# Three chunks of lead in a normalised spectral layer, and MLP tiles that span both images, on one core

## The edit

The diff does four things. In layer 1 `centre` runs `AHEAD` = 3 chunks ahead instead of one. An MLP tile is four image rows of both images (partitions are image and column, the four rows lie beside one another), and its loads and stores are two transfers of 64 partitions each. The first tile's last 96 channels are copied from the unit that still lies in SBUF, its other channels are loaded ahead of the last unit's stores, and its statistics stand between the last residual additions; at the other end the last tile's first 96 channels are copied from the MLP's result into layer 2's first unit. The start loads the constants in three pieces, and the second weights later; weights are staged on 128 partitions instead of 113. The buffers `mth` and `mtl` are split by tile parity, so that those of tile 0 lie elsewhere than the last unit.

```diff
-(C_D1, C_ID, C_D2, C_D2A, C_D2B, C_D5, C_D5H, C_D6) = [P * n for n in range(8)]
+AHEAD = 3
+C_D1, C_D2, C_D2A, C_D2B, C_SIGN = [P * n for n in range(5)]
+C_ID, C_D5, C_D5H, C_D6, C_COLS = [C_SIGN + SIGNS + P * n for n in range(5)]
...
-            mth = sb("mth", [P, 2, KC, TOKENS], F32R)
+            mth = [None, sb("mth1", [P, KC, TOKENS], F32R)]
+            mtl = [None, sb("mtl1", [P, KC, TOKENS], F32R)]
...
-            mtl = sb("mtl", [P, 2, KC, TOKENS], F32R)
+            mth[0] = sb("mth0", [P, KC, TOKENS], F32R)
+            mtl[0] = sb("mtl0", [P, KC, TOKENS], F32R)
...
-        def tile_view(a, n):
-            return a.rearrange("b (n j p) c -> p (b n) j c", p=P, j=4)[:, bass.ds(n, 1)].rearrange("p o j c -> p (o j) c")
+        def tile_view(a, b, n):
+            return a[b].rearrange("(n j w) c -> w n j c", w=SIDE, j=4)[:, bass.ds(n, 1)].rearrange("w o j c -> w (o j) c")
...
-                sp.dma_start(wstage[0:ROWS, unit % 2, :, :],
+                sp.dma_start(wstage[:, unit % 2, :, :],
...
+            def load_tile(r, n):
+                for b in range(BATCH):
+                    sp.dma_start(xm[b * SIDE:(b + 1) * SIDE, r], tile_view(after[1], b, n)).then_inc(m_loaded[r], 16)
...
+                    if unit == 2 * PAIRS - 1 and part == 1:
+                        sp.wait_ge(stored[buffer_of(unit)], LOADS * uses_before(unit) + 2 * 16 * BATCH)
+                        load_tile(1, 1)
...
                     if unit == 2 * PAIRS - 1:
+                        for n in range(PAIRS, 2 * PAIRS - 1):
+                            wait_stored(n)
+                        for b in range(BATCH):
+                            sp.dma_start(xm[b * SIDE:(b + 1) * SIDE, 0, :, 0:CHANNELS - PAIR],
+                                         tile_view(after[1], b, 0)[:, :, 0:CHANNELS - PAIR]).then_inc(m_loaded[0], 16)
                         sp.wait_ge(f2_done, groups_before(2 * BLOCKS))
                         sp.dma_start(w2raw[:, :].rearrange("p (k n) -> p k n", k=HC),
...
-                wait_stored(2 * PAIRS - 2)
                 wait_stored(2 * PAIRS - 1)
-                for r in range(2):
-                    sp.dma_start(xm[:, r], tile_view(after[1], r)).then_inc(m_loaded[r], 16)
-                sp.dma_start(b2row[:, :], b2.partition_broadcast(P)).then_inc(s_wts, 16)
...
                         if last and r == 1:
-                            for n in range(2):
-                                sp.wait_ge(m_stored[n], 16 * (TILES // 2 - 1))
-                            for b in range(BATCH):
-                                for part in range(PARTS if b == 0 else PARTS - 1):
-                                    load_rows(2 * PAIRS, b, part)
+                            sp.wait_ge(m_stored[0], 16 * BATCH * TILES // 2)
+                            sp.wait_ge(m_stored[1], 16 * BATCH * (TILES // 2 - 1))
+                            for part in range(PARTS):
+                                for b in range(BATCH):
+                                    load_rows(2 * PAIRS, b, part, PART_ROWS - (4 if part == PARTS - 1 else 0))
...
-                load_rows(2 * PAIRS, 1, PARTS - 1)
+                sp.wait_ge(tail_copied, 1)
-            sp.dma_start(const[:, 0:C_ID], consts[:, 0:C_ID]).then_inc(s_first, 16)
+            sp.dma_start(const[:, 0:C_D2], consts[:, 0:C_D2]).then_inc(s_first, 16)
             for n in range(2):
                 sp.dma_start(xs[0][n * SIDE:(n + 1) * SIDE, :, 0:BLOCK], image(x, n, 0, SIDE, 0)[:, :, 0:BLOCK]
                              ).then_inc(x_first, 16)
-            sp.dma_start(const[:, C_ID:], consts[:, C_ID:]).then_inc(s_const, 16)
+            sp.dma_start(const[:, C_D2:C_ID], consts[:, C_D2:C_ID]).then_inc(s_second, 16)
             load_weights(0)
-            load_weights(1)
             for n in range(2):
                 sp.dma_start(xs[0][n * SIDE:(n + 1) * SIDE, :, BLOCK:PAIR], image(x, n, 0, SIDE, 0)[:, :, BLOCK:PAIR]
                              ).then_inc(x_loaded[0], 16 * PARTS)
+            sp.dma_start(const[:, C_ID:], consts[:, C_ID:]).then_inc(s_const, 16)
             load_unit(1)
+            load_weights(1)
             load_unit(2)
...
# ScalarE, ahead of the MLP's tiles and behind them
+                act.wait_ge(res_ready, ROWCHUNKS * (2 * BLOCKS - 1) + 1)
+                act.activation(xm[:, 0, :, CHANNELS - PAIR:], xs[buffer_of(2 * PAIRS - 1)][:, 0:4, :],
+                               ACT.Copy).then_inc(head_copied, 1)
                 act.wait_ge(w2_loaded, 16)
-                for n in range(HC):
+                for n in range(HC // 2):
+                    split_second(n)
                 for k in range(KC):
                     turn(0, 0, k)
+                for n in range(HC // 2, HC):
+                    split_second(n)
                 iterate(act, TILES // 2, body)
+                act.wait_ge(om_ready, 4 * TILES)
+                act.activation(xs[buffer_of(2 * PAIRS)][:, SIDE - 4:, :], om[:, 1, :, 0:PAIR],
+                               ACT.Copy).then_inc(tail_copied, 1)
...
# VectorE
                 if norm:
-                    centre(CHUNKS)
+                    for n in range(CHUNKS, CHUNKS + AHEAD):
+                        centre(n)
...
-                            n = CHUNKS * (g + 1 - first) + L.f1_at.index(t) + 1
+                            n = CHUNKS * (g + 1 - first) + L.f1_at.index(t) + AHEAD
...
                 for k in range(ROWCHUNKS):
                     f6(g, k)
+                    if norm and k == 2:
+                        dve.wait_ge(head_copied, 1)
+                        statistics(0, 0)
+                if norm:
+                    normalise(0, 0)
...
             def split_input(r, i, k):
+                if r == 1 and k == 0 and first_of(i):
+                    dve.wait_ge(stored[buffer_of(2 * PAIRS - 1)], LOADS * (uses_before(2 * PAIRS - 1) + 1))
...
# GpSimd
+                        if unit == 2 * PAIRS:
+                            pool.wait_ge(tail_copied, 1)
                         pool.wait_ge(x_loaded[buffer_of(unit)], LOADS * (uses_before(unit) + 1))
...
                     if g == 0:
-                        pool.wait_ge(s_const, 16)
+                        pool.wait_ge(s_second, 16)
                         weights(0)
+                    if g == 1:
                         weights(1)
```

More of the change, by code:

```diff
@@ L38 @@
 RING = CHUNKS
+AHEAD = 3
 STATS = PAIRS + 1
-(C_D1, C_ID, C_D2, C_D2A, C_D2B, C_D5, C_D5H, C_D6) = [P * n for n in range(8)]
-C_SIGN = 8 * P
-C_COLS = C_SIGN + 5
+SIGNS = 5
+C_D1, C_D2, C_D2A, C_D2B, C_SIGN = [P * n for n in range(5)]
+C_ID, C_D5, C_D5H, C_D6, C_COLS = [C_SIGN + SIGNS + P * n for n in range(5)]
 ROWS = ONE_ROW + 1
@@ L212, in build @@
         TURN_BANKS, MM1_BANKS, MM2_BANKS = (6, 7), (4, 5), (0, 1, 2, 3)
-        s_first, s_const, s_wts = sem("s_first"), sem("s_const"), sem("s_wts")
+        s_first, s_second, s_const, s_wts = sem("s_first"), sem("s_second"), sem("s_const"), sem("s_wts")
         x_loaded = [sem(f"x_loaded{n}") for n in range(3)]
@@ L234, in build @@
         xh_ready, skip_ready = sem("xh_ready"), sem("skip_ready")
+        head_copied, tail_copied = sem("head_copied"), sem("tail_copied")
         turned, mt_ready, mt_high, mt_low = sem("turned"), sem("mt_ready"), sem("mt_high"), sem("mt_low")
@@ L274, in load_weights, with load_rows @@
                     sp.wait_ge(w_ready, W_STEPS * (unit - 1))
-                sp.dma_start(wstage[0:ROWS, unit % 2, :, :],
+                sp.dma_start(wstage[:, unit % 2, :, :],
                              spectral[layer].rearrange("(g k) p n -> p g k n", k=2)[:, i]
                              ).then_inc(w_loaded[unit % 2], 16)
-            def load_rows(unit, b, part):
-                sp.dma_start(xs[buffer_of(unit)][b * SIDE:(b + 1) * SIDE, part * PART_ROWS:(part + 1) * PART_ROWS, :],
-                             image(layer_in[unit // PAIRS], b, part * PART_ROWS, PART_ROWS, unit)
+            def load_rows(unit, b, part, rows=PART_ROWS):
+                first = part * PART_ROWS
+                sp.dma_start(xs[buffer_of(unit)][b * SIDE:(b + 1) * SIDE, first:first + rows, :],
+                             image(layer_in[unit // PAIRS], b, first, rows, unit)
                              ).then_inc(x_loaded[buffer_of(unit)], 16)
+            def load_tile(r, n):
+                for b in range(BATCH):
+                    sp.dma_start(xm[b * SIDE:(b + 1) * SIDE, r], tile_view(after[1], b, n)).then_inc(m_loaded[r], 16)
             def load_unit(unit):
@@ L325, in units @@
                                      w1.rearrange("(k p) n -> p k n", p=P)).then_inc(w1_loaded, 16)
+                        sp.dma_start(b2row[:, :], b2.partition_broadcast(P)).then_inc(s_wts, 16)
                     elif unit + 3 < last:
@@ L342, in body @@
                         if last and r == 1:
-                            for n in range(2):
-                                sp.wait_ge(m_stored[n], 16 * (TILES // 2 - 1))
```

(58 more changed lines are left out.)

## The computation

```python
def spectral(x, act, shrink):
    f = rfft2(x)                                  # over the 64 x 64 tokens
    o = act(f @ w1 + b1)                          # complex, 8 blocks of 48 channels
    o = o @ w2 + b2
    return irfft2(shrink(o)) 

x = spectral(x, relu, softshrink) + x             # layer 0
h = spectral(layer_norm(x), gelu, none) + x       # layer 1
m = layer_norm(h)                                 # over 384 channels of a token
x = gelu(m @ mlp_w1 + mlp_b1) @ mlp_w2 + mlp_b2 + h   # hidden width 1536
x = spectral(x, relu, softshrink) + x             # layer 2
x = spectral(x, relu, softshrink) + x             # layer 3
```

## The kernel as it stood

| what | before |
|---|---|
| median of 3 runs (lowest to highest) | 2245.77 us (2243.95 to 2249.59) |
| profiled execution's own time | 2253.02 us |
| its span in the trace | 2251.2 us |
| mean granted TensorE clock | 0.969 |
| TensorE matmul busy | 2075.1 us (92%) |
| VectorE, ScalarE, GpSimd busy | 926.7, 874.0, 428.5 us |
| DMA | 141.55 MB, mean 63 GB/s |

### Profiler output for the unedited kernel

The page is one execution under the profiler, slowest core; times in us unless marked ns, Lnnn a source line. Parts: engine busy times, 40 slices in busy tenths (PEclk is TensorE's granted clock), DMA queues, the critical chain, the costliest instruction groups (busy, mean ns, idle before and its releaser), DMA issues.

```text
span 2251.2 us, 76581 instructions
## 1 busy us (share of the span) xinstructions
PE 2075.1 (92%) x35424; PEld 1781.8 (79%) x35424; DVE 926.7 (41%) x1814; ACT 874.0 (39%) x1468; POOL 428.5 (19%) x425
## 2 busy tenths in 40 slices
PE   3999996788899699999999999999799999999997
PEld 2787873677776599999999999999688788878885
DVE  0354657545554333333333333332234333433443
ACT  1544445333333233333333333333344444444442
POOL 2121103744441100000000010000321210210200
PEclk8999997899999799999999999999899999999999
DMA  9615447303335200000100000004803455346214
GB/s 115 124 33 90 90 71 136 61 3 76 64 86 127 65 29 29 29 28 28 52 32 28 28 28 28 28 28 64 138 3 72 75 93 97 62 81 115 49 31 100
DMA packets 298861, 141.55 MB, mean 63 GB/s; under 512 B 275376, under 2 KB 297168, under 8 KB 298576
## 3 DMA queue, kind: packets, MB, share of 16 engines
q1 hardware_dynamic: 298576, 137.10, 31.8%
HBM read 74.16 MB, written 62.91 MB: 61 GB/s over the span
## 4 chain that ended last, share of the span: by engine, by line
PE 81%; issue 7%; DVE 5%; DMA 2%; SPq 2%; POOL 1%; ACT 1%; POOLq 0%; DVEq 0%; ACTq 0%
PE ps L544 18%; PE ps L559 18%; PE ps L449 9%; PE ps L403 8%; PE ps L419 7%; PE ps L433 7%; PE ps L466 7%; PE ps L481 5%; DVE xn L798 1%; DVE xn L796 1%; PE ps L529 1%; DMA wraw<-in_w 1%; DMA xs<-in_x 1%; SPq L280 1%; DMA wstage<-in_spectral 1%
## 5 line engine op out<-in xcount | busy, mean ns | idle before, releaser
L419 PEld LDWEIGHTS ps<-const,z 128*48 128x48 f32 x8384 | 287.8, 124 | 103.2 <-issue 71.1
L871 DVE TENSOR_TENSOR gl<-g,gh 128x512 fp32r<-128x512 f32 x192 | 156.8, 816 | 477.1 <-ACT gh L700 477.1
L739 DVE TENSOR_SCALAR clamp<-ps 128x384 f32<-128x384 f32 (+1 forms) x216 | 113.2, 524 | 557.3 <-PE ps L449 557.1
L697 ACT ACTIVATE g<-ps,colp 128x512 f32<-128x512 f32 x192 | 132.6, 690 | 531.3 <-PE ps L544 531.3
L403 PE MATMUL ps<-const,xn 128*64 128x64 f32 x6144 | 229.6, 229 | 107.4 <-POOL xn L957 41.3
L403 PEld LDWEIGHTS ps<-const,xn 128*64 128x64 f32 x6144 | 209.8, 144 | 111.5 <-issue 38.1
L449 PE MATMUL ps<-w,h 113*64 113x48 f32 (+1 forms) x8384 | 289.5, 220 | 7.9 <-issue 7.3
L419 PE MATMUL ps<-const,z 128*48 128x64 f32 (+1 forms) x8384 | 284.2, 218 | 7.8 <-issue 5.7
L641 ACT ACTIVATE h<-ps,w 113x512 f32<-113x512 f32 (+2 forms) x280 | 171.2, 612 | 288.8 <-PE ps L433 288.8
L449 PEld LDWEIGHTS ps<-w,h 113*64 113x64 f32 (+1 forms) x8384 | 264.3, 133 | 17.9 <-issue 12.4
L433 PE MATMUL ps<-zf,w 112*49 112x384 f32 (+5 forms) x1120 | 263.4, 533 | 1.2 <-issue 1.0
(11 more groups left out here) (65 smaller groups left out, 2378.6 us busy)
## 6 DMA issues: line engine op xcount, KB each, us to landing
after<-xs SPq DMA_DIRECT2D x96, 384.0 KB, 5.4
xs<-after SPq DMA_DIRECT2D x96, 384.0 KB, 8.8
xm<-after SPq DMA_DIRECT2D x16, 768.0 KB, 5.8
after<-om SPq DMA_DIRECT2D x16, 768.0 KB, 4.2
out<-xs SPq DMA_DIRECT2D x32, 384.0 KB, 5.4
xs<-in_x SPq DMA_DIRECT2D x24, 384.0 KB, 8.7
xs<-in_x SPq DMA_DIRECT2D x4, 768.0 KB, 11.7
wstage<-in_spectral SPq DMA_DIRECT2D x16, 185.4 KB
```

The source lines that it names most:

```text
L419: mm = pe.matmul(ps[a * SIDE:a * SIDE + BLOCK, F2_BANK, n * L.kh:(n + 1) * L.kh], z[:, g % 2, slot, :], basis(col + a * SIDE, L.kh), start ...
L697: act.activation(g[:, n % 2, :], ps[:, MM1_BANKS[n % 2], :], ACT.Gelu, bias=colp[:, n:n + 1]).then_inc(g_ready, 1)
L871: dve.tensor_tensor(gl[:, n % 4, :], g[:, n % 2, :], gh[:, n % 4, :], ALU.subtract).then_inc(g_low, 1)
```

## On the chip

Run time went down by 3.6%.

The changed kernel takes 2166.33 us (median of 4 runs, 2162.85 to 2166.89) against 2246.44 us before (4 runs, 2243.95 to 2249.59): a ratio of 0.9639, with a 95% interval of 0.9623 to 0.9656. The profiled execution took 2166.18 us, its span is 2164.1 us.

A forecast was written before the change was run, and what follows sets the result against it. TensorE, busy 92% of the span, was taken as the bound, with time won only where it waits: layer 1 27 us, start 7, layer 1 to MLP 18 plus 1, MLP to layer 2 7, sum 60, giving 2186 us (range 2174 to 2206).

The forecast's parts named there:

- Layer 1, forecast 27 us: Layer 1: three chunks of lead remove TensorE's 26 waits (32.9 us) for the normalised chunk, part returning in the first group; 27 us.
- The start, forecast 7 us: Start: with second weight load and most constants behind it, the first image pair's second half lands some 8 us earlier; 7 us.
- the price of the wider loads: Weight loads on more partitions: may give a microsecond or two more, outside the sum of 60 us.
- Layer 1 to MLP, forecast 18 us and one for the clock: Handover: store, reload and most statistics leave; first MLP matmul near 739 instead of 756.93 us; 18 us, plus 1 for the clock.
- The microsecond for the clock: Layer 1 to MLP: 1 us more if the clock, 0.50 there, falls less.
- MLP to layer 2, forecast 7 us: Handover: the 8.98 us wait for reloading the last rows becomes copies on ScalarE and GpSimd, about 2 us; 7 us less.
- The way to slower: Layer 1: VectorE waits for GpSimd before every eviction, 1.5 us per each of 48 chunks; about 2258 us; chance of slower 0.02.

## Review

### Why the prediction fell short

The main cause of the 80 us is layer 1. The profiled spans differ by 87.1 us, and 39.1 us of that are in layer 1, where the deeper lead took away 26 waits of TensorE; 20.0 and 7.8 us come from the two handovers, 17.7 us from the start, and the rest, 2.5 us, from the MLP and the last two layers. The forecast was 60 us: of the 27.1 us that it lacks against the spans, 12.1 are layer 1's and 10.7 the start's. With the lead of three chunks as the only change the kernel took 2207.72 us against 2249.27, and with everything but that lead it took 2203.90 against 2166.33 for the whole change.

**Layer 1, forecast 27 us, measured 39.1.** The prediction set out from the premise that time is won only where TensorE waits, and counted the waits for the normalised chunk, 32.9 us, less something given back in the first group. That size was about right: TensorE's idle time in the layer fell by 24.6 us. The place was not, as the first group gave back only about 1 us and most of the rest came from waits further on for which the profile shows no releaser (4.5 us before, 9.9 after). What it left out is what the waits did to the clock. They were short, none over 2.3 us, but in 420 to 460 us TensorE was granted a mean clock of 0.79, that is, part of the time 1.2 instead of 2.4 GHz, and the same 7,680 matmuls took 295.1 us of busy time instead of 280.6. The clock came and went with the lead in both directions: 295.65 us busy with the lead of one put back into the changed kernel, 282.77 us with the lead of three as the only change, where the stretch of 0.79 had 1.00. The step that failed is the term of layer 1, sized by the idle rows alone: it put the clock at nothing, and the clock gave another 14.5 us. The Trainium skill, page TensorE: Matmul & The Clock Gate, section "A second HAM failure mode: psum-queue depth-cycling", describes a kernel in which frequent micro-idles between matmul groups let the clock swing between its two levels. The trace agrees in kind: 26 waits of 1.3 us in the mean, and a mean clock of 0.79 in 420 to 460 us, 1.00 in 500 to 560 and 0.94 in 560 to 620.

**The start, forecast 7 us, measured 14 to 18.** The prediction held that the place of the second weight load in the queue, ahead of the second half of the first images, cost 7.86 us, that the new order and a smaller piece of constants would win 7, and that the wider weight loads were worth a microsecond or two. The step that failed is that last one, the price of the wider loads, which stood outside the sum: it was 14 to 18 us. A weight load of 113 rows is slow in itself: in 18 to 30 us the DMA engines moved 25 GB/s at a busy share of 0.08, with TensorE about to wait for data. It also slows what stands behind it in the queue: the issue of the first load of that second half took 8.67 us before, 7.23 with the new order and 113 rows, and 0.66 in the changed kernel, and the prediction had counted only the 7.86 us ahead of it. With 128 rows as the only change, layer 1 began at 375.48 us instead of 393.42 and the kernel took 2228.07 us against 2246.13; in the changed kernel with the second weight load back in its old place it took 2165.36 against 2166.33. Only with 113 rows does the order count: with the new order and 113 rows that second half reached TensorE at 37.14 us, against 46.17 before and 30.95 with the whole change. That kernel began layer 1 at 387.95 us, 5.5 us sooner than before and near the 7 forecast for the order, and took 2180.49 us, 14.2 more than the whole change.
**Layer 1 to MLP, forecast 18 us and one for the clock, measured 20.0.** The first MLP matmul was expected 11 us behind the last inverse transform and came 8.93 us behind it. The 6.7 us from the transposes to that matmul came as forecast (6.72). The statistics, counted at 2.5 us behind the last residual additions, ran among them and cost TensorE a wait of 1.91 us inside layer 1 instead. Both halves of the mechanism count: with the last channels taken through DRAM again, and the statistics behind the residual additions, the gap was 17.40 us. That rests on one trace of each: by the medians that kernel took 2171.17 us, 4.8 more, with intervals that overlap. The microsecond for the clock was not found whole: the MLP as a stretch became 0.5 us shorter.

**MLP to layer 2, forecast 7 us, measured 7.8.** The wait for the reload of the last rows, 8.98 us, shrank to 1.14 us where copies inside the chip replace it, as the prediction had it. This rests on the two traces; it was not undone by itself.

**The way to slower**, a VectorE that waits for GpSimd ahead of every eviction and costs TensorE 1.5 us for each of 48 chunks, did not come about. GpSimd is busy 37.68 of 40 us early in layer 1 of the changed kernel, but TensorE is busy 39.73 us of the same 40. Its price did not add up either: 48 times 1.5 is 72 us, and 2258 us follows only if all 60 us are won, the handovers included; with no gain at the handovers the same terms give 2284 us.

### What to carry to other kernels

Price a stretch with many short waits of TensorE by two rows, the waits and the granted clock: here the waits were 33 us, and with them went another 14.5 us of busy time at the lower clock. Look for stretches in which data are awaited while the DMA engines are nearly idle (0.08 here); there the shape of one transfer may be at fault rather than the order of the queue, and fifteen rows of padding were worth 18 us. Test a bundle by its parts in both directions, one part alone and all but that part, since what a part is worth can depend on the others: the order of the loads was worth 9 us at the first chunk of the images' second half with 113 rows, and with 128 under 2 us there (32.73 against 30.95) and nothing at the start of layer 1 (375.48 against 375.72).

### What the runs showed of the hardware

- One weight transfer of 113 rows (185.4 KB) took 13.27 us on the chain of the kernel before, which is 14 GB/s; with 128 rows (210.0 KB) the median from issue to landing was 7.2 us, queueing included. Two such loads held the issuing queue for 8.23 us with 113 rows and for 0.95 us with 128.
- Four waits of at most 2.3 us, 8.1 us in all within 420 to 460 us, came with a mean granted clock of 0.79 there; with the lead of three alone, and no such waits, the clock in that stretch was 1.00. Not every stretch with waits lost the clock: in 500 to 560 us of the kernel before, with six waits of 5.7 us in all, it was 1.00. What a wait must be to bring it down was not measured.
- VectorE's second step on a chunk (128x512) had a median of 693 ns before and 1376 ns in the changed kernel, where VectorE and GpSimd were busy 30.55 and 37.68 us of 40 early in layer 1 (17.95 and 21.84 in 420 to 460 us before); GpSimd's addition of the same size went from 1623 to 1946 ns. That the two slow each other is a reading of these numbers and was not tested by itself. It cost TensorE nothing that shows, since the chunks now come early.
